# Multiplying both key tiles of four heads with their values in one visit of TensorE

### What is the reference?

```python
x = x + layernorm(attn(layernorm(x)))          # A
n1 = ln(layernorm(x))                          # sandwich block, on the new x
# for each of two experts m of the attention: B0, B1
scores = einsum('mbhtk,mbhsk->mbhts', q, kk) / sqrt(KD)
attn = softmax(scores, axis=-1)
ctx = einsum('mbhts,mbhsk->mbthk', attn, v)    # <- the products with the values
x2 = xin + einsum('mbtd,bm->btd', ctx_projected, mha_probs)
# then: ln, top 2 of 8 experts, gelu(n2 @ w1) @ w2, layernorm, residual
```

### What was edited?

A quad's two key tiles are multiplied in one visit, after heads 1, 5, 9 and 13, instead of in two visits, after each odd head. Both halves of the heads share one bank of `o_ps`, and the bank that this frees becomes a third one for the plain scores. ScalarE's copies and some of TensorE's other work stand after other heads. The tables of the first and last slots are changed in the same way as those shown here.

```diff
-    "B0": [(2, "shift1", "B0", 0, "Y"), (2, "mix", "B", -1, "X"), (4, "route", "A", 1, "Y"), (6, "turn1", "A", 3, "X"),
-           (8, "values", "A", 4, "Y"), (11, "shift0", "B1", 0, "Y"), (14, "turn0", "B0", 0, "X")],
+    "B0": [(2, "shift1", "B0", 0, "Y"), (3, "mix", "B", -1, "X"), (4, "route", "A", 1, "Y"), (7, "turn1", "A", 3, "X"),
+           (7, "values", "A", 4, "Y"), (11, "shift0", "B1", 0, "Y"), (15, "turn0", "B0", 0, "X")],
...
-        s_ps = [ctx.enter_context(nc.psum_tensor(f"s_ps{i}", [128, 512], F32)) for i in range(2)]
+        s_ps = [ctx.enter_context(nc.psum_tensor(f"s_ps{i}", [128, 512], F32)) for i in range(3)]
...
-        o_ps = [ctx.enter_context(nc.psum_tensor(f"o_ps{i}", [128, 512], F32)) for i in range(2)]
+        o_ps = ctx.enter_context(nc.psum_tensor("o_ps", [128, 512], F32))
...
-                wait(pe, s_max, 16 * i + h - 1)
+                wait(pe, s_max, 16 * i + h - 2)
                 for q in range(QT):
-                    last = pe.matmul(s_ps[h % 2][:, q * T:(q + 1) * T], qs[r][0:SHIFT, h, q * 128:(q + 1) * 128],
+                    last = pe.matmul(s_ps[(r + h) % 3][:, q * T:(q + 1) * T], qs[r][0:SHIFT, h, q * 128:(q + 1) * 128],
...
-                        wait(pe, o_saved, 2 * i + quad // 2 - 1)
-                o = o_ps[quad // 2]
+                        wait(pe, o_saved, 2 * i + quad // 2)
+                o = o_ps[:, (quad // 2) * T:(quad // 2 + 1) * T]
...
-                    if h in (1, 3) and last and real(k, last[1]):
-                        probs_v(k, *last, 3, h // 2)
-                    if h % 2 and h >= 5 and attend and real(k, attend[1]):
-                        probs_v(k, *attend, (h - 5) // 4, (h - 5) // 2 % 2)
+                    if h == 1 and last and real(k, last[1]):
+                        for q in range(QT):
+                            probs_v(k, *last, 3, q)
+                    if h in (5, 9, 13) and attend and real(k, attend[1]):
+                        for q in range(QT):
+                            probs_v(k, *attend, h // 4 - 1, q)
...
-                       (11, save_shift, "B1", 0, 0), (12, send_shift, "B1", 0, 0), (11, save_heads, "B0", 0, 0), (12, route_exp, 1)],
+                       (11, save_shift, "B1", 0, 0), (12, send_shift, "B1", 0, 0), (10, save_heads, "B0", 0, 0), (12, route_exp, 1)],
```

More of the change, by code:

```diff
@@ L763, in probs_v @@
                     tile = (q * H + h) * VSTEP - ODD * odd
-                    last = pe.matmul(o[VW * g:VW * (g + 1), 0:T], vext[r][:, tile:tile + VW], probs[:, h, q * T:(q + 1) * T],
+                    last = pe.matmul(o[VW * g:VW * (g + 1), :], vext[r][:, tile:tile + VW], probs[:, h, q * T:(q + 1) * T],
                                      start=(odd == 0 and q == 0), stop=(odd == 1 and q == QT - 1))
@@ L817, in down @@
                         for c in range(FC):
-                            last = pe.matmul(o_ps[par][:, q * 128:(q + 1) * 128],
+                            last = pe.matmul((o_ps, s_ps[2])[par][:, q * 128:(q + 1) * 128],
                                              hidden[par][:, e, c * T + q * 128:c * T + (q + 1) * 128], w2s[par][:, e, c * D:(c + 1) * D],
@@ L866, in save_heads @@
                 wait(act, o_ps_t, 2 * i + half - 1)
-                act.activation(heads_out[:, half, :], o_ps[half][:, 0:T], ACT.Copy).then_inc(o_saved, 1)
+                act.activation(heads_out[:, half, :], o_ps[:, half * T:(half + 1) * T], ACT.Copy).then_inc(o_saved, 1)
             def save_shift(k, kind, off, half):
@@ L964, in _ @@
                               (8, save_v, "A", 2), (12, save_shift, "A", 0, 0), (13, send_shift, "A", 0, 0)],
-                "attend A0": [(2, save_shift, "A", 0, 1), (3, send_shift, "A", 0, 1), (8, save_norm_x, 3), (9, save_heads, "A", 0, 0),
+                "attend A0": [(2, save_shift, "A", 0, 1), (3, send_shift, "A", 0, 1), (8, save_norm_x, 3), (10, save_heads, "A", 0, 0),
                               (11, save_shift, "A", 1, 0), (12, send_shift, "A", 1, 0), (13, save_qk, "A", 3, 0), (13, save_qk, "A", 3, 1),
@@ L967, in _ @@
                               (13, save_qk, "A", 3, 2)],
-                "attend A1": [(2, save_shift, "A", 1, 1), (3, send_shift, "A", 1, 1), (4, save_heads, "A", 0, 1), (9, save_v, "A", 3),
-                              (11, save_shift, "A", 2, 0), (12, send_shift, "A", 2, 0), (12, save_heads, "A", 1, 0), (15, scale_inner, 0)],
+                "attend A1": [(2, save_shift, "A", 1, 1), (3, send_shift, "A", 1, 1), (2, save_heads, "A", 0, 1), (9, save_v, "A", 3),
+                              (11, save_shift, "A", 2, 0), (12, send_shift, "A", 2, 0), (10, save_heads, "A", 1, 0), (15, scale_inner, 0)],
@@ L970, in _ @@
                 "attend A2": [(0, save_norm1, 0), (2, save_shift, "A", 2, 1), (3, send_shift, "A", 2, 1),
-                              (4, save_heads, "A", 1, 1), (4, save_qk, "B0", 0, 0), (4, save_qk, "B0", 0, 1),
+                              (2, save_heads, "A", 1, 1), (4, save_qk, "B0", 0, 0), (4, save_qk, "B0", 0, 1),
                               (5, save_qk, "B0", 0, 2), (9, save_v, "B0", 0), (11, save_shift, "A", 3, 0), (12, send_shift, "A", 3, 0),
-                              (12, save_heads, "A", 2, 0), (13, save_qk, "B1", 0, 0), (13, save_qk, "B1", 0, 1), (13, save_qk, "B1", 0, 2)],
+                              (10, save_heads, "A", 2, 0), (13, save_qk, "B1", 0, 0), (13, save_qk, "B1", 0, 1), (13, save_qk, "B1", 0, 2)],
@@ L974, in _ @@
                 "attend A3": [(1, scale_inner, 1), (2, save_shift, "A", 3, 1), (3, send_shift, "A", 3, 1), (4, save_v, "B1", 0),
-                              (4, save_norm_x, 4), (5, save_heads, "A", 2, 1), (6, save_norm1, 1), (8, save_qk, "A", 4, 0), (8, save_qk, "A", 4, 1),
+                              (4, save_norm_x, 4), (2, save_heads, "A", 2, 1), (6, save_norm1, 1), (8, save_qk, "A", 4, 0), (8, save_qk, "A", 4, 1),
                               (9, save_qk, "A", 4, 2), (12, route_exp, 0), (12, save_shift, "B0", 0, 0), (13, send_shift, "B0", 0, 0),
-                              (13, save_heads, "A", 3, 0), (14, save_qk, "B0", 1, 0), (14, save_qk, "B0", 1, 1), (15, save_qk, "B0", 1, 2)],
@@ L978, in _ @@
-                "first B0": [(2, save_shift, "B0", 0, 1), (3, send_shift, "B0", 0, 1), (5, save_heads, "A", 3, 1),
+                              (10, save_heads, "A", 3, 0), (14, save_qk, "B0", 1, 0), (14, save_qk, "B0", 1, 1), (15, save_qk, "B0", 1, 2)],
+                "first B0": [(2, save_shift, "B0", 0, 1), (3, send_shift, "B0", 0, 1), (2, save_heads, "A", 3, 1),
                             (7, save_qk, "B1", 1, 0), (7, save_qk, "B1", 1, 1), (8, save_qk, "B1", 1, 2),
                             (9, scale_inner, 2), (9, route_exp, 1), (10, save_v, "B0", 1), (11, save_shift, "B1", 0, 0),
-                            (12, send_shift, "B1", 0, 0), (12, save_heads, "B0", 0, 0)],
@@ L982, in _ @@
-                "first B1": [(2, save_shift, "B1", 0, 1), (3, send_shift, "B1", 0, 1), (4, save_heads, "B0", 0, 1), (5, save_v, "B1", 1),
+                            (12, send_shift, "B1", 0, 0), (10, save_heads, "B0", 0, 0)],
+                "first B1": [(2, save_shift, "B1", 0, 1), (3, send_shift, "B1", 0, 1), (2, save_heads, "B0", 0, 1), (5, save_v, "B1", 1),
                             (7, save_norm1, 2), (9, save_qk, "B0", 2, 0), (9, save_qk, "B0", 2, 1), (10, save_qk, "B0", 2, 2), (10, save_norm2, -1),
@@ L984, in _ @@
                             (11, save_shift, "B0", 1, 0), (12, send_shift, "B0", 1, 0), (12, save_context, "B0", 0),
-                            (12, save_heads, "B1", 0, 0)],
-                "next B0": [(2, save_shift, "B0", 1, 1), (3, send_shift, "B0", 1, 1), (4, save_heads, "B1", 0, 1),
+                            (10, save_heads, "B1", 0, 0)],
+                "next B0": [(2, save_shift, "B0", 1, 1), (3, send_shift, "B0", 1, 1), (2, save_heads, "B1", 0, 1),
                             (7, save_qk, "B1", 2, 0), (7, save_qk, "B1", 2, 1), (8, save_qk, "B1", 2, 2),
@@ L988, in _ @@
                             (9, scale_inner, 3), (9, route_exp, 2), (10, save_v, "B0", 2), (10, save_context, "B1", 0), (11, save_shift, "B1", 1, 0),
-                            (12, send_shift, "B1", 1, 0), (12, save_heads, "B0", 1, 0)],
-                "next B1": [(2, save_shift, "B1", 1, 1), (3, send_shift, "B1", 1, 1), (4, save_heads, "B0", 1, 1), (5, save_norm2, 0), (5, save_v, "B1", 2),
+                            (12, send_shift, "B1", 1, 0), (10, save_heads, "B0", 1, 0)],
+                "next B1": [(2, save_shift, "B1", 1, 1), (3, send_shift, "B1", 1, 1), (2, save_heads, "B0", 1, 1), (5, save_norm2, 0), (5, save_v, "B1", 2),
@@ L991, in _ @@
                             (7, save_norm1, 3), (9, save_qk, "B0", 3, 0), (9, save_qk, "B0", 3, 1), (10, save_qk, "B0", 3, 2),
                             (11, save_shift, "B0", 2, 0), (12, send_shift, "B0", 2, 0), (12, save_context, "B0", 1),
-                            (12, save_heads, "B1", 1, 0)],
```

(33 more changed lines are left out.)

### What did one profiled run look like?

The page is one execution under the profiler, slowest core; times in us unless marked ns, Lnnn a source line. Parts: engine busy times, 40 slices in busy tenths (PEclk is TensorE's granted clock), DMA queues, the critical chain, the costliest instruction groups (busy, mean ns, idle before and its releaser), DMA issues.

```text
span 890.6 us, 24919 instructions
## 1 busy us (share of the span) xinstructions
PE 831.9 (93%) x7652; PEld 507.1 (57%) x7652; DVE 704.5 (79%) x1857; ACT 636.0 (71%) x1386; POOL 265.1 (30%) x420
## 2 busy tenths in 40 slices
PE   4888788999999999999999999999999999998995
PEld 2344444656656656655665656565665555554884
DVE  5768586898989898888888888888797877781776
ACT  4366565787887877777877777777787777667651
POOL 4214342323232324242323333333322231100233
PEclk9999898999999999999999999999999999999998
DMA  7621443232322223222232322223231432200011
GB/s 179 107 45 37 88 121 105 70 91 67 87 68 79 79 70 88 66 77 78 75 84 69 89 66 73 82 71 91 64 98 37 103 79 67 71 12 2 13 41 42
DMA packets 57086, 65.25 MB, mean 73 GB/s; under 512 B 6179, under 2 KB 50852, under 8 KB 52516
## 3 DMA queue, kind: packets, MB, share of 16 engines
q1 hardware_dynamic: 55300, 63.74, 27.1%
q10 hardware_dynamic: 1728, 0.79, 0.3%
HBM read 42.69 MB, written 20.97 MB: 71 GB/s over the span
## 4 chain that ended last, share of the span: by engine, by line
PE 70%; issue 4%; ACT 4%; DVE 4%; POOL 2%; DVEq 1%; DMA 1%; ACTq 0%; POOLq 0%
PE o_ps L764 20%; PE e_ps L746 19%; PE s_ps L736 15%; PE miscY L684 4%; PE miscX L659 3%; PE miscY L690 3%; ACT probs L861 2%; PE miscX L724 2%; PE miscY L671 1%; DVE rowmax L1097 1%; PE miscX L715 1%; ACT heads_out L867 1%; DMA qs<-shiftrow 1%; POOL result L620 1%; POOL rsf L614 1%
## 5 line engine op out<-in xcount | busy, mean ns | idle before, releaser
L1097 DVE TENSOR_REDUCE rowmax<-s_ps 128x2 f32<-128x512 f32 x768 | 513.5, 684 | 125.2 <-PE s_ps L736 121.8
L861 ACT ACTIVATE probs<-e_ps 128x512 f32<-128x512 f32 x768 | 444.3, 597 | 157.0 <-PE e_ps L746 151.5
L736 PE MATMUL s_ps<-ks,qs 126*128 126x256 bf16 x1536 | 301.0, 278 | 15.1 <-DVE rowmax L1097 7.4
L746 PE MATMUL e_ps<-qs,ks 128*128 128x256 bf16 x1536 | 299.2, 277 | 13.0 <-ACT probs L861 6.5
L764 PE MATMUL o_ps<-probs,vext 128*32 128x256 f32 x3072 | 247.5, 394 | 0.1
L746 PEld LDWEIGHTS e_ps<-qs,ks 128*128 128x128 bf16 x1536 | 123.3, 99 | 144.5 <-ACT probs L861 81.0
L736 PEld LDWEIGHTS s_ps<-ks,qs 126*128 126x128 bf16 x1536 | 146.3, 99 | 50.5 <-DVE rowmax L1097 21.0
L764 PEld LDWEIGHTS o_ps<-probs,vext 128*32 128x32 f32 x3072 | 60.7, 108 | 82.5 <-issue 77.7
L365 POOL TENSOR_TENSOR rest<-qk,parts 128x512 f32<-128x512 f32 x47 | 55.2, 1174 | 166.0 <-ACT parts L901 166.0
L373 POOL TENSOR_TENSOR parts<-rest,parts 128x512 bf16<-128x512 f32 x47 | 54.4, 1157 | 3.8
L867 ACT ACTIVATE heads_out<-o_ps 128x256 f32<-128x256 f32 x96 | 36.2, 377 | 15.8 <-PE o_ps L764 12.0
(11 more groups left out here) (133 smaller groups left out, 848.1 us busy)
## 6 DMA issues: line engine op xcount, KB each, us to landing
part_scratch<-parts SPq DMA_DIRECT2D x48, 384.0 KB, 2.8
qs<-part_scratch SPq DMA_DIRECT2D x47, 192.0 KB
ks<-part_scratch SPq DMA_DIRECT2D x47, 192.0 KB
qs<-part_scratch SPq DMA_DIRECT2D x47, 128.0 KB
ks<-part_scratch SPq DMA_DIRECT2D x47, 128.0 KB
qs<-part_scratch SPq DMA_DIRECT2D x49, 64.0 KB
ks<-part_scratch SPq DMA_DIRECT2D x49, 64.0 KB
out<-result SPq DMA_DIRECT2D x16, 128.0 KB, 1.8
```

The costliest lines, as they stand in the source:

```text
L736: last = pe.matmul(s_ps[h % 2][:, q * T:(q + 1) * T], qs[r][0:SHIFT, h, q * 128:(q + 1) * 128], ks[r][0:SHIFT, h, :], start=True, stop=True)
L746: last = pe.matmul(e_ps[h % 2][:, q * T:(q + 1) * T], ks[r][:, h, q * 128:(q + 1) * 128], qs[r][:, h, :], start=True, stop=True)
L861: act.activation(probs[:, h, :], e_ps[h % 2][:, :], ACT.Exp).then_inc(e_done, 1)
L1097: dve.tensor_reduce(rowmax[:, h // HALF, :, h % HALF:h % HALF + 1], s_ps[h % 2][:, :].rearrange("p (q n) -> p q n", q=QT), AX_X, ALU.max). ...
```

### What were the times without the change?

| | |
|---|---|
| time, median of 3 | 889.23 us (889.11 to 890.08) |
| profiled execution, its own time | 892.44 us |
| its span | 890.6 us, granted TensorE clock 0.986 |
| busy: TensorE, VectorE, ScalarE, GpSimd | 831.9, 704.5, 636.0, 265.1 us |
| chain that ended last: TensorE | 70% of the span |
| of that, products with the values (L764) | 20% of the span |
| TensorE, score products, waited for VectorE's maxima | 7.4 us in all, 18 times |
| TensorE, shifted scores, waited for ScalarE's exps | 6.5 us in all, 16 times |
| one row maximum (VectorE), one exp (ScalarE) | 684 ns, 597 ns, 768 of each |

### What was expected?

The prediction took TensorE's own stream to bound the middle of the run. Joining 192 pairs saves 43 us, less about 15 us that does not reach the end, a gain of 28 us: 861 us, range 846 to 877.

### Faster or slower?

Change in run time: +0.97%.

| | before | after |
|---|---|---|
| time, median | 889.65 us (889.11 to 892.10, 4 runs) | 898.86 us (898.04 to 899.33, 4 runs) |
| ratio, 95% interval | | 1.0097 (1.0076 to 1.0118) |
| span of the profiled execution | 890.6 us | 896.8 us |
| busy: TensorE, VectorE, ScalarE | 831.9, 704.5, 636.0 us | 802.6, 719.0, 627.9 us |
| chain that ended last: TensorE | 70% | 60% |

A forecast was written before the change was run, and what follows sets the result against it.

The forecast's parts named there:

- The price of a visit: On TensorE, a visit adds 0.66 us, about 0.225 us beyond its columns; a joined one should take 1.095 us.
- VectorE covered by the third score bank: During a joined visit, 1.53 us between shifted-score products, the third score bank keeps VectorE supplied: 3 x 0.684 = 2.05 us.
- I take off a third, about 15 us: In the loop, local surpluses of maxima, exps and their side work keep about 15 us of the saving from the end.
- the 43 us saved: On TensorE's stream, joining the visits into 192 pairs saves 43 us, about 39 of it in the loop.
- the strongest way to the other side: After each joined visit, starved ScalarE makes TensorE wait 0.25 us at two shifted-score banks, 48 us: 894 us; slower 0.11.
- the 28 us: Whole kernel: the predicted net gain, 28 us, after about 15 us is taken off the saving; faster 0.85.

### Why was the prediction wrong: the waits at the side-work banks?

The prediction was 861 us with a range of 846 to 877; the change measured 898.86 against 889.65 us, slower by 1.0%. The main cause: joining the visits shortens TensorE's stream by 2.73 us per step of the pipeline (three slots, 46.92 us), but the waits at X and Y, the two PSUM banks of TensorE's side work (`miscX` and `miscY`), rise from 0.43 to 3.70 us per step: TensorE works in order and stands until ScalarE or VectorE has read the piece before. The step becomes 1.18 us longer. With the same visits and banks, and six pieces of side work placed so that these waits fall to 0.86 us per step, the kernel took 875.61 us, 0.983 of before; the same places with split visits and two score banks took 897.05 us. Of the rise of 3.27 us, 1.91 us is there with every piece of TensorE's side work in its old place (2.34 us at X and Y), so it came with the joined visits and what the change put beside them (the third score bank, the shared output bank, ScalarE's copies of the heads after other heads); the rest came with the moved pieces.

**The price of a visit: right.** It was read from starts, 0.66 us for a visit, of which 0.225 us is more than its columns, and 1.095 us was foreseen for a joined one. Measured: 0.31 + 1.00 - 0.22 = 1.09 us, and 2.73 us less stream per step of 12 pairs, which is 0.228 us for each pair. The Trainium skill, TensorEngine Tiling (Array Packing), section Key Properties, says that a change of tiling mode drains TensorE. The trace agrees as far as it goes: a product that follows the score product in the same mode starts 0.22 us after it, one in column groups 0.31 us after it. How much of the way out is drain and how much is stagger no run here separates.

**VectorE covered by the third score bank: right in the main, and worth more than it seemed.** Waits for maxima rose only from 0.35 to 0.51 us a step. With joined visits and the scores going round two banks the kernel took 931.99 us, and these waits took 3.58 us a step.

**"I take off a third, about 15 us": wrong, and this is the step that failed.** That was the part of the 43 us saved that would not reach the end; some 52 us went (43 expected, 9 us slower instead). The term was argued from the mean load of VectorE and ScalarE and from the score banks alone, and the strongest way to the other side was put there as well: ScalarE starved after each joined visit, 0.25 us of TensorE's time each, which is 3.0 us a step and would have ended at 894 us. That lies near the measured time by luck: the waits for exps did grow, but from 1.02 to 1.57 us a step, a sixth of what X and Y added. They took the larger part only in the six slots behind the loop, where none of TensorE's side work was moved: there 24 joined visits shorten the stream by 5.4 us, and exps took back 3.2 us, X and Y 0.8 us. The prediction did not look at banks X and Y, nor at the places that the diff gives the side work. Before, these waits were small (9.4 us of idle time in all, without old waits of 10 us at the start and near the end). Between two pieces on one bank there often stood a visit of 0.66 us, and that was time in which ScalarE or VectorE read the bank; the rise of 1.91 us with these pieces in their old places fits this.

One case shows how it comes about. In slot B1 norm2 and then context go through bank X, and ScalarE copies norm2 out in between. TensorE before:

```profile
382.73 0.44 PE L659 MATMUL miscX<-ident,u 128*128 128x128 f32 x2
383.00 0.38 PE L746 MATMUL e_ps<-qs,ks 128*128 128x256 bf16 x2
383.22 0.38 PE L736 MATMUL s_ps<-ks,qs 126*128 126x256 bf16 x2
383.44 0.28 PE L671 MATMUL miscY<-identb,shift 128*128 128x128 bf16 x2
383.55 0.38 PE L746 MATMUL e_ps<-qs,ks 128*128 128x256 bf16 x2
383.77 0.38 PE L736 MATMUL s_ps<-ks,qs 126*128 126x256 bf16 x2
384.08 0.64 PE L764 MATMUL o_ps<-probs,vext 128*32 128x256 f32 x8
384.71 0.41 PE L715 MATMUL miscX<-ident,context 128*128 128x128 f32 x2
```

TensorE after, and below it ScalarE in the same stretch:

```profile
386.08 0.41 PE L659 MATMUL miscX<-ident,u 128*128 128x128 f32 x2
386.87 0.28 PE L671 MATMUL miscY<-identb,shift 128*128 128x128 bf16 x2 [0.38 <-DVE shift L1117]
386.99 0.38 PE L746 MATMUL e_ps<-qs,ks 128*128 128x256 bf16 x2
387.47 0.39 PE L736 MATMUL s_ps<-ks,qs 126*128 126x256 bf16 x2
388.70 0.41 PE L715 MATMUL miscX<-ident,context 128*128 128x128 f32 x2 [0.83 <-ACT n2t L942]
```

```profile
386.51 0.38 ACT L869 ACTIVATE heads_out<-o_ps 128x256 f32<-128x256 f32 x1
387.41 0.60 ACT L863 ACTIVATE probs<-e_ps 128x512 f32<-128x512 f32 x1 [0.52 <-PE e_ps L746]
387.90 0.56 ACT L942 ACTIVATE n2t<-miscX,col 128x256 f32 x1
```

Before, norm2 and context are 1.98 us apart with a visit between them, and nobody waits. After, norm2 comes one head later, no visit is left at head 11, and ScalarE's copy is listed after the exp of head 11. Norm2's record ends at 386.49. ScalarE then copies the heads until 386.89 and idles 0.52 us for that exp, whose scores TensorE starts only at 386.99, since shift0 held it back for VectorE. The copy starts at 387.90, and TensorE's next start after 387.47 is at 388.70, 1.23 us where 0.22 is usual. This place alone costs 1.01 of the 3.70 us a step. Two engines that each work their list in order wait for each other in turn. Putting this one piece back, with ScalarE's copy, gave 5.2 us; a wait half as long (4.9 us of idle time for 10.2) came up ahead of norm2 itself, for VectorE's read of the piece before it on the same bank.

**The places of the side work.** The places that the change gave it are a loss either way: 18 us with split visits (907.31 us with the moves alone) and 9 us with joined ones, for with every piece of TensorE's side work in the loop back in its old place the joined visits gave 889.76 us, neither gain nor loss, against 898.86 us. So the joined visits are not slower by themselves; the moves are what turned no gain into a loss. With split visits the larger part of that loss was waits for maxima (0.84 of 1.63 us a step). With joined ones what decides is whether each side-work bank has been read when its next piece comes. The shared output bank was not run apart; ahead of the visits TensorE waited some 0.02 us a step after the change and 0.06 us before it.

**What of the 28 us was ever to be had.** The best arrangement that was run gained 13.6 us on 889.25 us. In it the waits for exps and maxima together were 1.45 us a step above those of before, half of the 2.73 us. Engines that cannot follow a shorter stream at once thus do take a share, though they did not decide this outcome. Whether other places would bring the rest was not tried.

### What carries over to other kernels?

When the busiest engine's stream gets shorter or bunches its work, look at every pair of pieces that share a buffer on it and ask what time stood between them and who must read the buffer meanwhile; the filler you remove may be the slack that hid that read. Read waits from the spacing of starts and sum them per loop step, since many small waits do not show as idle time. A regrouping is priced only together with the places of the other work in the list: here the same joined visits with the same three score banks gave 0.983, 1.000 and 1.010 of the time before, by places alone.

### What did the runs show that I had not expected?

A third score bank is worth 33 us under joined visits (931.99 us with the scores round two banks, 898.86 us round three), although VectorE is busy only 85% of the middle stretch after the change (569.48 of 670 us). And moving pieces of side work by one head, with no instruction added, cost 18 us on the kernel before (907.31 us).
